# Moving a pair of row sums one stage later and a PSUM copy ahead of an exponential in a fused attention and mixture-of-experts kernel

## The chip, the cores and the metric

The kernel runs as one program on all 8 cores of one Trainium2 chip, each core on its own 256 of the 2048 tokens. The metric is the device time in microseconds (us) of the slowest core, lower being better.

## The reference

A layer in two halves, all in fp32. `_layernorm` subtracts the mean and divides by sqrt(variance + 1e-5), with no learned scale.

```python
# x: (2, 1024, 128), 16 heads of 64, one shared key/value head of 64
q  = (ln(x) @ Wq) * 64 ** -0.5                 # 16 heads
kv = concat([null_kv, ln(x) @ Wkv])            # 1025 keys, the values are the same rows
attn = softmax(where(causal, q @ kv.T, -max))
x = x + ln((attn @ kv) @ Wout)
# experts: 8 of width 352, the 2 best of a softmax gate, and a shared one of width 192
y = sum_e comb[:, e] * (silu(h @ w1[e]) * (h @ w3[e])) @ w2[e] + shared(h)   # h = ln(x)
x = x + ln(y)
```

## The kernel before, in words

The order of work is written out by hand: each engine has one program (a block per engine), and semaphores (`wait_ge`, `then_inc`) tie them together. An engine works through its own program in the order written.

**Quads and steps.** The 16 heads are treated as four quads q = 0 to 3 of four heads. A quad's scores are made transposed, keys down the partitions and 4 x 256 query columns across, in steps. Quad 0 has six steps, s = 0 to 5; quads 1 and 2 have five each (s = 6 to 10 and 11 to 15), whose first has key tile 0 alone; quad 3 has six. Of a step:

- TensorE `score(s)` (lines 814 to 877): a high-part and a low-part matmul for each piece (L839, L843), then a mask matmul (L869), into one of two pairs of PSUM banks `scores`. At the first step of a quad all high parts come first, and then, past quad 0, the previous quad's last `weigh` is placed according to the branch at lines 1040 to 1045: for s = 6, `weigh(5)` stands between the high and the low parts.
- ScalarE takes the exponential (lines 655 to 673): of key tile 0 into `psums` (L664), which serves as the running sum for the denominator, of the others into `probs` (L671).
- GpSimd adds the others onto `psums` (`add_up`, L421). It also makes low parts of the expert weights (`low_experts`, `wu_lo`, L482) in between.
- TensorE `weigh(s)` (lines 883 to 906) multiplies by the values and accumulates the heads in one PSUM bank, `o_ps` (L897, edge keys L904), for all steps of the quad. Its last matmul raises `av_done`.

**The heads copy.** `o_ps` holds one quad. `take_heads` (L603) on ScalarE copies it to `o_sb`, waiting for `av_done`, and raises `o_copied`; the first `weigh` of the next quad waits for `o_copied` (line 888) and for `probs_ready` of its own step (line 885). In quad 1 that is `weigh(6)`. ScalarE's work just before that step is a copy of the gate selector, `sel` (L687).

**The row maxima of the next quad.** While a quad q is weighed, the row maxima of quad q + 1 are made: 14 units, each a matmul (L796) into one of three rotating PSUM banks `misc`, reduced by VectorE (`maxima`: L1204 with the mask, followed by a small accumulator read, or L1208 without). A unit's matmul waits until VectorE is done with the unit three uses earlier (`take`, line 759). TensorE's order at a quad's first step is: next step's scores, units 0 and 1, the quad's first `weigh`, units 2, 3 and 4, scores again. Unit 4 reuses the bank of unit 1. The units of a stage are counted here from 0 and named u0, u1 and so on.

**VectorE's program** for stages q = 0, 1, 2 is the loop at lines 1326 to 1350: the units in TensorE's order, the low parts of the queries (`low_queries`, L1193, which ends stage 0), the turned maxima spread over `q_hi` (L1229), and at the end of stages 1 and 2 `normalize_quad(q - 1)` (L1237, L1239, L1242, L1253), which writes `heads_out` from `o_sb` and the reciprocal denominators. Two sums stand at the beginning of stage q = 1: the output weights' row sums `w_sum` (L1330) and the tokens' row sums `x_sum` (L1332). `w_sum` is first used at L1370 and `x_sum` at L697 and L1371, all after the three stages.

Of the kernel before, what the change touches and what calls it, by code (L numbers as in the profile page):

```python
# [61 lines left out]
def sandwich_layer(nc, x_own, x_keys, wq, wide_f, wide_b, wout, w_up, sw2, w2, select, out):  # L62
# [55 lines left out]
    def total(parts):  # L118
        return sum(QH * (t1 - t0) for _, t0, t1 in parts)

    def others(s):

        return [part for part in steps[s][1] if part[0]]
# [6 lines left out]
    def edge_groups(s):  # L130

        q = steps[s][0]
        if s == start[q + 1] - 1:
            return (KB // 2, KB) if q == QUADS - 1 else (0, KB)
        return (0, KB // 2) if s == LQ + BLOCK_STEPS - 1 else None
# [37 lines left out]
    def fill_of(q):  # L173
        if q == QUADS - 1:
            return {0: [("den", q - 1, 0)]}
        made, count = {}, 0
        for pos, kinds in (FILL if q else FIRST_FILL).items():
            made[pos] = []
            for kind in kinds:
                if kind == "den":  # L180
                    if q > 0:
                        made[pos].append(("den", q - 1, 0))
                elif kind == "q":
                    if q + 2 < QUADS:
                        made[pos].append(("q", q + 2, 0))
                else:
                    made[pos].append((kind, q + 1, count if kind == "max" else 1))
                    count += kind == "max"
        assert count == U
        return made  # L190
# [21 lines left out]
    with ExitStack() as ctx:  # L212
        def sb(name, shape, dt=F32):
            return ctx.enter_context(nc.sbuf_tensor(name, shape, dt))

        def sem(name):
            return ctx.enter_context(nc.semaphore(name))
# [33 lines left out]
        o_sb = sb("o_sb", [P, 2, HALF])  # L251
# [41 lines left out]
        o_ps = ctx.enter_context(nc.psum_tensor("o_ps", [P, CH], F32))  # L293
# [25 lines left out]
        av_done, o_copied, summed, sums_ready = sem("av_done"), sem("o_copied"), sem("summed"), sem("sums_ready")  # L319
# [26 lines left out]
        def step_cols(s):  # L346
            return scores[:, s % 2, :, :].rearrange("p b n -> p (b n)")
# [203 lines left out]
        def _(act):  # L551
# [22 lines left out]
            def high_queries(q):  # L574

                bank = pairs_of(query_bank(q))
                act.wait_ge(q_filled, q + 1)
                if q == 0:
                    act.wait_ge(rows_cleared, 1)
                for odd in range(2 if q else 1):  # L580
                    act.activation(queries_of(rounded_queries(q), q, odd)[0:DH], bank[odd * DH:(odd + 1) * DH], ACT.Copy
                                   ).then_inc(q_high, 1)

            def high_experts(c):
                act.wait_ge(up_loaded[c], 16)
                act.activation(wu_hi[:, :, chunk(c)], wu_raw[:, c % NRAW, :, :], ACT.Copy).then_inc(up_high, 1)  # L586

            def high_down(n):

                if n == 0:  # L590
                    act.wait_ge(down_loaded, DOWN_LOADS)

                    act.wait_ge(q_filled, QUADS)
                i0, i1 = DOWN_CUT[n]
                rows = PIECES[i0][1]
                act.activation(down_hi[0:rows, i0:i1, :], down_w[0:rows, i0:i1, :], ACT.Copy).then_inc(down_high, 1)

            def take_heads(q, src, dst):

                if q >= 2:  # L600

                    act.wait_ge(o_done, q - 1)
                act.activation(dst, src, ACT.Copy).then_inc(o_copied, 1)  # L603
# [50 lines left out]

            for s, (q, parts) in enumerate(steps):
                pos, first = place[s], 0
                act.wait_ge(scores_ready, s + 1)
                if parts[0][0] == 0:
                    _, t0, t1 = parts[0]
                    if q >= 2 and t0 == 0:  # L660

                        act.wait_ge(den_filled, q - 1)
                    first = QH * (t1 - t0)
                    done = act.activation(psums[:, q % 2, QH * t0:QH * t1], step_cols(s)[:, 0:first], ACT.Exp)  # L664
                if others(s):
                    if step_no[s] >= NPB:

                        old = slot_step[step_no[s] - NPB]
                        act.wait_ge(av_done, old + 1)
                        act.wait_ge(summed, sums_after[old])  # L670
                    done = act.activation(probs[:, step_no[s] % NPB, 0:total(parts) - first],  # L671
                                          step_cols(s)[:, first:total(parts)], ACT.Exp)
                done.then_inc(probs_ready, 1)
                if edge_groups(s):
                    e0, e1 = (QH * g for g in edge_groups(s))
                    act.activation(probs_edge[:, q % 2, e0:e1],
                                   step_cols(s)[0:KB, total(parts):total(parts) + e1 - e0], ACT.Exp
                                   ).then_inc(edge_ready, 1)
                if pos == 0 and q:
                    act.wait_ge(av_done, s)  # L680
                    take_heads(q - 1, o_ps[:], o_sb[:, (q - 1) % 2, :])
                for kind, of, _ in fill_of(q).get(pos - 1, []):
                    if kind == "q":
                        high_queries(of)
                if s == SEL_AT:
                    act.wait_ge(sel_loaded, 16)
                    act.activation(sel[:].rearrange("e g n -> e (g n)"), sel_raw, ACT.Copy).then_inc(sel_ready, 1)  # L687
                for c in HIGH_AT.get(s, ()):
                    high_experts(c)
                for n in DOWN_AT.get(s, ()):  # L690
                    high_down(n)
                if s == BLOCK_STEPS - 1:
                    high_queries(1)
# [476 lines left out]
        def _(dve):  # L1170
            links = [0]

            def link(ins):

                links[0] += 1
                ins.then_inc(vec, 1)
                dve.wait_ge(vec, links[0])
# [10 lines left out]
            def low_queries(q):  # L1188
                bank = pairs_of(query_bank(q))
                for odd in range(2):  # L1190
                    part = queries_of(q_split, q, odd)
                    dve.wait_ge(q_high, 2 * q + odd + 1)
                    dve.tensor_tensor(part[DH:P], bank[odd * DH:(odd + 1) * DH], part[0:DH].bitcast(F32),  # L1193
                                      ALU.subtract).then_inc(q_low, 1)
# [15 lines left out]
            def whole_maxima(q, groups=slice(0, KB), n=U):  # L1210
                dve.wait_ge(unit_max, U * q + n)
                if q or groups.start:

                    dve.wait_ge(mt_filled, q + 1 if q else 1)
                dve.tensor_reduce(m_all[:, groups], m_part[:, groups, :], AX_X, ALU.max).then_inc(m_ready, 1)
# [40 lines left out]
            def normalize_quad(q):  # L1256
                normalize(q, misc[:, use_no["den", q, 0] % MB, :], slice(0, HALF), slice(2 * q, 2 * q + 2),
                          slice(0, TOK), o_sb[:, q % 2, :], True)
# [65 lines left out]
            spread_rows(0, 1)  # L1324
            low_queries(1)
            for q in range(QUADS - 1):
                if q == 1:

                    dve.wait_ge(wout_loaded, 16)
                    link(dve.tensor_reduce(w_sum[:], wout_sb[:], AX_X, ALU.add))  # L1330
                    dve.wait_ge(own_loaded, 16)
                    dve.tensor_reduce(x_sum[:], x_sb[:], AX_X, ALU.add).then_inc(x_summed, 1)  # L1332
                    dve.wait_ge(x_summed, 1)
                work = [use for pos, made in sorted(fill_of(q).items()) for use in made]
                for use in [use for use in work if use[0] == ("den" if q else "q")]:

                    work.remove(use)
                    work.append(use)
                for kind, of, i in work:
                    if kind == "q":  # L1340
                        low_queries(of)
                    elif kind == "max":
                        maxima(of, i)
                        if i == U - 1:
                            whole_maxima(of)
                    elif kind == "mt":
                        for half in range(2):
                            spread_rows(of, half)
                    elif kind == "den":
                        normalize_quad(of)  # L1350
# [171 lines left out]
```

## Time and profile before

| | us |
|---|---|
| median of 3 runs | 125.67 (125.36 to 126.33) |
| the profiled execution's own time | 125.27 |
| its span, slowest core (core 7) | 123.5 |
| spans of all eight cores | 122.4 to 123.5 |

The span runs from a core's first to its last instruction; the time has some 1.8 us around it. All rows are of core 7. Times within a trace count from the span's start.

### The profile page before, as it was taken

The page shows a single profiled execution, that of the slowest core. Times are in us where ns is not written, and L with a number is a line of the kernel's source. Part 1 is how long each engine was busy: PE and PEld are TensorE (multiplying, and loading weights), DVE is VectorE, ACT ScalarE, POOL GpSimd, SP SyncE. Part 2 cuts the span into 40 slices and gives each one's busy share as a digit, 9 for nine tenths or more (in the row PEclk, how much of TensorE's full clock was granted, in tenths as well). Part 3 has the DMA queues.
Part 4 walks back from the last instruction along what each step waited for, and adds up shares of the span by engine and source line. Part 5 has one row for each costly group of instructions (what it writes and reads, how often), then busy time and mean ns, then how long its engine had stood idle before and what let it go on. Part 6 is the DMA issues. An engine that isn't in the chain of part 4 may idle for free.

```text
span 123.5 us, 2357 instructions; the slowest of 8 cores (122.4 to 123.5 us)
## 1 busy us (share of the span) xinstructions
PE 115.1 (93%) x795; PEld 82.9 (67%) x795; DVE 91.7 (74%) x251; ACT 77.4 (63%) x166; POOL 79.7 (65%) x82
## 2 busy tenths in 40 slices
PE   6998999999999889899998999999899999999960
PEld 2346667676855755366664576787499999998940
DVE  5695598887869866766868994685558499999913
ACT  4066895838389481258764533275857999965681
POOL 7012970698999999934989367086360899957700
PEclk9999999999999999999999999999999999999998
DMA  2899999248122350400000000000000000000001
GB/s 83 207 221 299 224 321 358 114 126 186 23 42 90 55 155 0 88 0 5 0 0 0 0 0 5 3 0 0 0 5 0 0 0 0 5 3 0 0 0 43
DMA packets 4463, 8.21 MB, mean 67 GB/s; under 512 B 412, under 2 KB 3676, under 8 KB 4324
## 3 DMA queue, kind: packets, MB, share of 16 engines
q1 hardware_dynamic: 4452, 8.07, 24.1%
q8 instruction: 6, 0.10, 0.3%
q14 instruction: 5, 0.04, 0.1%
HBM read 7.15 MB, written 0.13 MB: 59 GB/s over the span
## 4 chain that ended last, share of the span: by engine, by line
PE 69%; POOL 12%; issue 7%; ACT 5%; DVE 4%; POOLq 1%; DVEq 0%
PE o_ps L897 12%; POOL probs L547 12%; PE misc L796 10%; PE misc L954 8%; PE scores L843 7%; PE scores L839 6%; PE scores L1114 4%; PE misc L897 3%; PE misc L810 2%; PE misc L781 2%; PE scores L954 2%; PE misc L945 2%; PE scores L869 1%; PE misc L804 1%; DVE q_split L1193 1%
## 5 line engine op out<-in xcount | busy, mean ns | idle before, releaser
L421 POOL TENSOR_TENSOR psums<-psums,probs 128x512 f32<-128x512 f32 (+6 forms) x27 | 29.9, 1108 | 9.0 <-ACT probs L671 3.6
L671 ACT ACTIVATE probs<-scores 128x512 f32<-128x512 f32 (+3 forms) x20 | 15.3, 769 | 14.6 <-PE scores L869 6.4
L547 POOL TENSOR_TENSOR probs<-probs,comb_wide 128x256 f32<-128x256 f32 x22 | 18.4, 869 | 6.6 <-ACT comb_wide L742 4.5
L1204 DVE CUSTOM_DVE_ANT_0 misc<-misc,wideb_sb 128x258 f32<-128x258 f32 (+2 forms) x32 | 14.6, 470 | 4.8 <-PE misc L796 4.6
L482 POOL TENSOR_TENSOR wu_lo<-wu_raw,wu_hi 128x752 fp32r<-128x752 f32 x8 | 14.2, 1788 | 3.4 <-ACT wu_hi L586 3.4
L1420 DVE TENSOR_TENSOR q_split<-probs,q_hi 128x256 fp32r<-128x256 f32 (+1 forms) x24 | 15.3, 658 | 0.8 <-ACT q_hi L730 0.8
L839 PE MATMUL scores<-q_split,keys_both 128*128 128x512 f32 (+3 forms) x48 | 15.7, 358 | 0.0
L1208 DVE TENSOR_REDUCE m_part<-misc 128x1 f32<-128x384 f32 (+2 forms) x24 | 13.0, 554 | 3.3 <-PE misc L796 3.2
L843 PE MATMUL scores<-q_hi,keys_both 128*128 128x512 f32 (+3 forms) x48 | 14.9, 353 | 0.0
L897 PE MATMUL o_ps<-probs,v_sb 128*64 128x256 f32 (+6 forms) x108 | 12.0, 352 | 0.0
L796 PE MATMUL misc<-keys_both,q_split 128*128 128x258 f32 (+5 forms) x42 | 11.5, 362 | 0.5 <-DVE q_split L1193 0.5
L730 ACT ACTIVATE q_hi<-probs 128x256 fp32r<-128x256 f32 (+1 forms) x24 | 9.4, 414 | 2.6 <-POOL probs L547 2.6
L664 ACT ACTIVATE psums<-scores 128x512 f32<-128x512 f32 (+1 forms) x6 | 4.4, 740 | 10.3 <-PE scores L869 6.4
L954 PE MATMUL misc<-key_scale 128*128 128x512 bf16 x31 | 9.7, 482 | 1.0 <-POOL eps_sb L471 1.0
L843 PEld LDWEIGHTS scores<-q_hi,keys_both 128*128 128x128 f32 x48 | 8.8, 188 | 2.6 <-issue 1.6
L1414 DVE TENSOR_TENSOR probs<-xk_sb,scores 128x256 f32<-128x256 f32 (+1 forms) x23 | 9.2, 410 | 1.4 <-ACT xk_sb L719 1.4
L1114 PE MATMUL scores<-xo_hi,wu_hi 128*128 128x256 f32 (+1 forms) x46 | 9.6, 289 | 0.6 <-DVE xo_hi L1386 0.4
L897 PEld LDWEIGHTS o_ps<-probs,v_sb 128*64 128x64 f32 x108 | 6.5, 136 | 4.9 <-issue 3.0
L839 PEld LDWEIGHTS scores<-q_split,keys_both 128*128 128x128 f32 x48 | 8.7, 189 | 1.5 <-issue 0.4
L796 PEld LDWEIGHTS misc<-keys_both,q_split 128*128 128x128 f32 x42 | 6.7, 189 | 4.2 <-issue 2.4
L719 ACT ACTIVATE xk_sb<-scores 128x256 f32<-128x256 f32 (+1 forms) x23 | 8.5, 379 | 1.3 <-DVE probs L1414 0.5
L1114 PE MATMUL scores<-xo_hi,wu_lo 128*128 128x256 f32 (+1 forms) x46 | 9.1, 280 | 0.0
(195 smaller groups left out, 262.2 us busy)
## 6 DMA issues: line engine op xcount, KB each, us to landing
wu_raw<-w_up SPq DMA_DIRECT2D x8, 376.0 KB, 6.8
down_w<-w SPq DMA_DIRECT2D x1, 1408.0 KB, 13.0
q_hi<-q_split SPq DMA_DIRECT2D x3, 256.0 KB, 5.2
wout_sb<-wout SPq DMA_DIRECT2D x1, 512.0 KB, 9.8
heads_out<-select SPq DMA_DIRECT2D x1, 504.0 KB
psums<-wq SPq DMA_DIRECT2D x1, 384.0 KB, 6.3
xk_sb<-x_keys SPq DMA_DIRECT2D x2, 128.0 KB, 3.2
xk_sb<-x_keys SPq DMA_DIRECT2D x1, 256.0 KB, 4.5
```

The source lines that it names most:

```text
L421: eng.tensor_tensor(acc, acc, probs[:, step_no[s] % NPB, off:off + w], ALU.add).then_inc(summed, 1)
L482: pool.tensor_tensor(wu_lo[:, :, chunk(c)], wu_raw[:, c % NRAW, :, :], wu_hi[:, :, chunk(c)].bitcast(F32), ALU.subtract).then_inc(up_low, 1)
L547: pool.tensor_tensor(hidden[0:rows, i % NH, :], hidden[0:rows, i % NH, :], comb_wide[0:rows, gate, :], ALU.mult).then_inc(scaled, 1)
L671: done = act.activation(probs[:, step_no[s] % NPB, 0:total(parts) - first], step_cols(s)[:, first:total(parts)], ACT.Exp)
L796: mm = pe.matmul(bank[:, 0:n], queries_now[:, g * P:(g + 1) * P], k_hi[:, c0:c0 + n], start=True, stop=True)
L839: pe.matmul(dst, k_hi[:, kb * P:(kb + 1) * P], q_split[:, q % QB, cols], start=first, stop=False, skip_group_check=True)
L843: return pe.matmul(dst, k_lo[:, kb * P:(kb + 1) * P], q_hi[:, par, cols], start=False, stop=True, skip_group_check=True)
L897: mm = pe.matmul(bank[odd * DH:(odd + 1) * DH, dst], v_sb[:, kb, :], parity_of(src, odd), start=kb == 0 and (t0 == 0 or q == QUADS - 1), s ...
L954: pe.matmul(bank.rearrange("p (j n) -> p j n", j=CH // P), some, some.unsqueeze(1).broadcast_to([P, CH // P, P]), start=True, stop=True, s ...
L1114: mm = pe.matmul(up_bank(i)[0:rows, m, :], weights[:, m, c0:c0 + rows], tokens[:], start=m == 0 and weights is wu_hi and tokens is xo_hi, ...
L1204: dve.tensor_tensor_reduce(out=bank, in0=bank, in1=maskn[:, 3 * P + 2 - n:], scale=1.0, scalar=LOWEST, op0=ALU.add, op1=ALU.max, accum_out ...
L1420: dve.tensor_tensor(hidden_lo[0:rows, i % NHS, :], hidden[0:rows, i % NH, :], hidden_hi[0:rows, i % NHS, :].bitcast(F32), ALU.subtract).th ...
```

## The change

`take_heads` for quad 0 moves from behind the exponentials of step s = 6 to in front of them, with its wait for `av_done`. Quads 2 and 3 keep the old order. The two sums move on VectorE from the beginning of stage q = 1 to the beginning of stage q = 2, with their waits for the loads and for each other. Nothing is added or left out.

```diff
             for s, (q, parts) in enumerate(steps):
                 pos, first = place[s], 0
+                if pos == 0 and q == 1:
+                    act.wait_ge(av_done, s)
+                    take_heads(q - 1, o_ps[:], o_sb[:, (q - 1) % 2, :])
                 act.wait_ge(scores_ready, s + 1)
...
-                if pos == 0 and q:
+                if pos == 0 and q > 1:
                     act.wait_ge(av_done, s)
                     take_heads(q - 1, o_ps[:], o_sb[:, (q - 1) % 2, :])
...
             for q in range(QUADS - 1):
-                if q == 1:
+                if q == 2:
 
                     dve.wait_ge(wout_loaded, 16)
                     link(dve.tensor_reduce(w_sum[:], wout_sb[:], AX_X, ALU.add))
                     dve.wait_ge(own_loaded, 16)
                     dve.tensor_reduce(x_sum[:], x_sb[:], AX_X, ALU.add).then_inc(x_summed, 1)
                     dve.wait_ge(x_summed, 1)
```

## Rows read from the trace of the kernel before

**Rows 1.** The page, part 1: busy us (share of the span) and instructions of each engine.

```profile
PE 115.1 (93%) x795; PEld 82.9 (67%) x795; DVE 91.7 (74%) x251; ACT 77.4 (63%) x166; POOL 79.7 (65%) x82
```

**Rows 2.** The chain that ended last, in order of time: start us, us, what.

```profile
36.28 0.22 PE o_ps L904 x4
...
38.20 0.60 ACT o_sb L603
38.80 0.14 issue
```

**Rows 3.** Timeline of ScalarE: start us, us, line, shapes, count [idle before <-releaser].

```profile
35.07 1.69 ACT L687 ACTIVATE sel<-heads_out 72x1792 fp32r<-72x1792 f32 x1
37.27 1.03 ACT L664 ACTIVATE psums<-scores 128x1024 f32<-128x1024 f32 x1 [0.52 <-PE scores L869]
...
38.67 1.03 ACT L671 ACTIVATE probs<-scores 128x1024 f32<-128x1024 f32 x1
```

**Rows 4.** Timeline of TensorE's matmuls at the start of quad 1.

```profile
38.12 0.29 PE L869 MATMUL scores<-wideb_sb 128*128 128x128 bf16 x2
38.22 0.47 PE L796 MATMUL misc<-keys_both,q_split 128*128 128x130 f32 x2
38.93 1.08 PE L897 MATMUL o_ps<-psums,v_sb 128*64 128x512 f32 x4 [0.24 <-ACT o_sb L603]
39.94 0.79 PE L796 MATMUL misc<-keys_both,q_split 128*128 128x386 f32 x3
```

**Rows 5.** The same view at the start of quad 2.

```profile
55.58 0.47 PE L796 MATMUL misc<-keys_both,q_split 128*128 128x130 f32 x2
55.98 1.08 PE L897 MATMUL o_ps<-psums,v_sb 128*64 128x512 f32 x4
56.99 0.69 PE L796 MATMUL misc<-keys_both,q_split 128*128 128x386 f32 x3
```

**Rows 6.** Timeline of VectorE around the start of stage 1.

```profile
36.39 1.41 DVE L1193 TENSOR_TENSOR q_split<-misc,q_split 64x512 fp32r<-64x512 f32 x2
37.83 1.22 DVE L1330 TENSOR_REDUCE w_sum<-wout_sb 128x8 f32<-128x1024 f32 x1
39.09 0.42 DVE L1332 TENSOR_REDUCE x_sum<-x_sb 128x2 f32<-128x256 f32 x1
39.54 0.30 DVE L1204 CUSTOM_DVE_ANT_0 misc<-misc,wideb_sb 128x130 f32<-128x130 f32 x1
...
40.14 0.14 DVE L1204 DVE_READ_ACCUMULATOR2_ANT m_part<- 128x1 f32 x1
```

**Rows 7.** TensorE's weight loads (PEld) for u4, in stage 1 and in stage 2.

```profile
40.34 0.19 PEld L796 LDWEIGHTS misc<-keys_both,q_split 128*128 128x128 f32 x1
...
57.28 0.19 PEld L796 LDWEIGHTS misc<-keys_both,q_split 128*128 128x128 f32 x1
```

**Rows 8.** Timeline of VectorE around the start of stage 2.

```profile
53.99 0.69 DVE L1253 TENSOR_TENSOR heads_out<-o_sb,inv 128x512 f32<-128x512 f32 x1
55.92 0.30 DVE L1204 CUSTOM_DVE_ANT_0 misc<-misc,wideb_sb 128x130 f32<-128x130 f32 x1 [1.24 <-PE misc L796]
...
56.52 0.14 DVE L1204 DVE_READ_ACCUMULATOR2_ANT m_part<- 128x1 f32 x1
57.48 0.57 DVE L1204 CUSTOM_DVE_ANT_0 misc<-misc,wideb_sb 128x386 f32<-128x386 f32 x1 [0.81 <-PE misc L796]
```

**Rows 9.** Timeline of GpSimd: two additions, a low part, and its next addition.

```profile
27.82 0.72 POOL L421 TENSOR_TENSOR psums<-psums,probs 128x256 f32<-128x256 f32 x1 [0.17 <-POOL psums L421]
...
51.87 1.78 POOL L482 TENSOR_TENSOR wu_lo<-wu_raw,wu_hi 128x752 fp32r<-128x752 f32 x1
57.20 2.66 POOL L421 TENSOR_TENSOR psums<-psums,probs 128x896 f32<-128x896 f32 x2 [3.56 <-ACT probs L671]
...
73.60 0.98 POOL L421 TENSOR_TENSOR psums<-psums,probs 128x256 f32<-128x256 f32 x1 [0.17 <-PE o_ps L904]
```

**Rows 10.** Timeline of VectorE: the normalisation of quad 2's heads.

```profile
73.11 0.86 DVE L1253 TENSOR_TENSOR heads_out<-o_sb,inv 128x512 f32<-128x512 f32 x1
```

## The prediction

> **What bounds the kernel now.** I read the busy shares first. TensorE is busy 93% of the span, the next engine 74% [rows 1]. So the kernel ends earlier only if TensorE has less to do or waits less, and this change takes no work from it: all that there is to win are its waits. Next I read the chain that ended last around the start of quad 1, where both edits lie. It goes from quad 0's last edge matmuls through the exponential of s = 6 to the heads copy (38.20, 0.60 us) and after 0.14 us more to the next weighing [rows 2]. Then the timelines of each engine there, to see what the waiting engine could have done and what comes next, and the same places one quad later, where TensorE does not wait for the copy and so shows what the sequence takes on its own.
>
> Two waits of TensorE lie there.
>
> First wait, for the heads copy. In quad 1 units u0 and u1 start at 38.22 and the weighing at 38.93, 0.24 us of it recorded as idle and put down to the copy [rows 4]. In quad 2 the same two units are followed by the weighing after 55.98 - 55.58 = 0.40 us [rows 5]. Since matmuls overlap, starts are the better measure: the wait costs 0.71 - 0.40 = 0.31 us.
>
> Second wait, for VectorE's maxima. It is not shown as idle, since it hides in an overlapping group: the three units u2 to u4 take 0.79 us in quad 1 and 0.69 us in quad 2 [rows 4, 5]. The weight load of u4 shows it: it comes 57.28 - 56.99 = 0.29 us behind the start of u2 in stage 2, and 40.34 - 39.94 = 0.40 us in stage 1 [rows 4, 5, 7]. u4 reuses u1's bank, and u1's accumulator read ends at 40.14 + 0.14 = 40.28, 0.06 us ahead of that load [rows 6, 7]. So TensorE loses 0.11 us to VectorE, which is late because it spent 37.80 to 39.54 on the two sums [rows 6].
>
> **The heads copy moved forward (first edit).** What it needs is ready early: quad 0's last edge matmul ends at 36.28 + 0.22 = 36.50 in the chain [rows 2]. ScalarE is on the selector copy until 35.07 + 1.69 = 36.76, and then idle for 0.52 us until the scores of s = 6 are there at 37.27 [rows 3]. Two ScalarE instructions in a row start up to 0.10 us before the one ahead ends (38.20 against 37.27 + 1.03) [rows 2, 3], so the copy occupies 38.67 - 38.20 = 0.47 us of the engine, though it takes 0.60 [rows 2, 3]. In its new place it starts at 36.66 to 36.76 and ScalarE is free at about 37.13 to 37.26. The exponential then still starts at 37.27 and ends at 38.30. Nothing is added, the 0.47 us goes into the 0.52 us of idle time.
> What is queued behind the added wait on ScalarE are both exponentials of s = 6 and 7, but the wait was met 0.16 us or more before the engine comes to it. Behind the exponential the copy is gone, so that of s = 7 moves from 38.67 to about 38.36, where its scores are done (38.12 + 0.29 = 38.41 by the modelled end, [rows 3, 4]).
> What is late next for TensorE: the weighing needs the exponential at 38.30, and the hand-over cost 0.14 us after the copy [rows 2], so it could start at 38.44; TensorE itself comes to it at 38.22 + 0.40 = 38.62 [rows 4, 5]. TensorE's own order decides, with 0.18 us to spare, and the weighing starts 0.31 us earlier. Bounds: 0 if the exponential slips by the copy's whole 0.5 us, and 0.31, since the wait isn't longer.
>
> **The sums out of stage 1 (second edit, what it frees).** This edit is what lets the first one through. With the sums left in place u1's read would still end at 40.28 and u4's load still come at 40.34: all 0.31 us would turn into a longer wait for u4. With the sums gone VectorE is free from 37.80, u0 and u1 arrive at about 38.5, and their maxima are done near 39.3, far ahead of u4's load at 40.34 - 0.31 - 0.11 = 39.92. So TensorE gains 0.31 + 0.11 = 0.42 us by u4. After that VectorE waits for TensorE in both kernels and everything is a chain that starts from TensorE, so I carry the 0.42 us on unchanged.
>
> **The sums into stage 2 (what they cost there).** VectorE's normalisation ends at 53.99 + 0.69 = 54.68 and it then idles 1.24 us until u0 at 55.92 [rows 8]. The sums with their waits occupied 39.54 - 37.80 = 1.74 us [rows 6]. So u0 comes 1.74 - 1.24 = 0.50 us later against TensorE. From u0's start to the end of u1's read is 40.28 - 39.54 = 0.74 us when the two run without a gap [rows 6]. On the clock of before: the read ends at 54.68 + 1.74 + 0.74 = 57.16, plus 0.06 gives 57.22, and u4's load wants to go at 57.28 [rows 7, 8]. It just fits, with 0.06 us spare, and the cover is VectorE's own lead. If that cover is gone each 0.1 us costs 0.1 us. Behind it VectorE has another 0.81 us of idle time before u2 [rows 8], so the delay ends there: 57.16 is before 57.48. Bounds: nothing, and 0.50 us if TensorE had no tolerance at all.
>
> Beside it stands contention. The normalisation of quad 2's heads, two inputs in SBUF, took 0.86 us [rows 10] against 0.69 us for quad 0's, which met no GpSimd work [rows 8]; the GpSimd addition that overlapped it took 0.98 us against 0.72 us for one of its size [rows 9]. In the new kernel quad 0's normalisation comes at 53.99 - 0.42 = 53.57, while GpSimd's low part still runs until 51.87 + 1.78 = 53.65, being bound by its own chain. So it can lose 0.08 us, at most the 0.17 us of the pair of rows; less the 0.06 us spare, TensorE loses 0.02 to 0.11 us. The sums themselves would run at 54.3 to 55.9 on the new clock, when GpSimd is idle (3.56 us before 57.20) [rows 9].
> On that the Trainium skill, SBUF — State Buffer, section "Who interferes with whom", says that an instruction of VectorE with two SBUF inputs and one of GpSimd that reads SBUF exclude each other for their whole length, while a reduction never takes part. By it the normalisation would wait until 53.65, 0.08 us, and the sums would disturb nobody wherever they stand; the slower pair of rows 9 and 10 agrees with its first half.
>
> **Sum.** 0.31 + 0.11 - (0 to 0.11) = 0.31 to 0.42 us. I take 0.40. On the profiled execution that is 125.27 - 0.40 = 124.87. The median of before is 0.40 above its profiled execution; taken from the median it is 125.67 - 0.40 = 125.27, and I forecast 125.3. That is 0.3%, well below the 1% that a measurement of this kernel can tell from no change.
>
> **Rivals.**
> Nothing comes through. The gain at 38.9 is real but is eaten before the end: the exponential slips behind the copy, or a step that did not move with TensorE ends a wait later (GpSimd's chain in stage 1 is not shifted). For it: GpSimd is close to full there and ends its low part only 0.34 us before the normalisation. Against it: it idles 3.56 us right after, and 0.18 us of slack stands behind the exponential. Time 125.67, so 125.5 to 125.8.
> The sums stall stage 2 (slower). Place: u4's load in stage 2, waiting for u1's maximum. Price: what VectorE comes late beyond the 0.06 us of spare. It decides against the change from the point where VectorE is more than 0.06 + 0.42 = 0.48 us later than I worked out, for instance if the sums run longer there and the waits between them add up. At the 0.50 us bound on top of the normalisation's 0.17 us, that is 0.67 - 0.48 = 0.2 us slower: 125.9. Against it: both sums have fixed sizes, and their 1.74 us already contains their waits.
> A larger gain. VectorE starts stage 1 1.7 us earlier, and if the later waits in stage 1 (u5 before the next queries) also hung on it, TensorE would gain some 0.3 us more: 125.0. Against it: these follow a matmul, not VectorE's backlog.
> The change does nothing, because the copy isn't what TensorE waits for, is part of the first rival: the chain names the copy and 0.14 us stands between them.
>
> **Chances.** Forecast (0.3 to 0.45 us faster) 0.64; nothing comes through 0.15; slower through stage 2 0.07; larger gain 0.08; something unseen, of either sign 0.06. The runs of before spread from 125.36 to 126.33, so a median of as few can lie 0.3 to 0.4 us off. The forecast with that is 124.9 to 125.7; the range takes in the larger gain below and the slower case above: 124.7 to 126.0. Faster by over 1% (below 124.4) would need three times the waits that I found: 0.05. Slower by over 1% (above 126.9): 0.03. Within 1%: 0.92.
>
> **What would show it.** On the changed trace, less the same offset for all: the copy right behind the selector copy, before the exponential of s = 6, which starts no later than before; u0 to the weighing 0.40 us instead of 0.71; u2 to u4's load 0.29 instead of 0.40; VectorE with the two sums behind quad 0's normalisation and hardly any idle time between; u4's load in stage 2 at 0.29 to 0.40 us behind u2. Wrong would be: a wait of that weighing for `probs`, u4's load in stage 2 over 0.4 us behind u2, or a distance from quad 1's to quad 3's scores that differs from before by more than 0.1 us.

## The result and the profile after

| | before | after |
|---|---|---|
| median of 20 runs, us | 125.56 (124.94 to 126.39) | 125.11 (124.62 to 126.16) |
| ratio after / before, 95% interval | | 0.9964 (0.9948 to 0.998) |
| profiled execution: span, slowest core, us | 123.5 | 123.3 |

The change saves 0.45 us, by the interval 0.25 to 0.65 us. The forecast was 0.40, from 125.67 to 125.3.

Line numbers behind the first added lines are 3 higher after the edit (L839 is now L842, L897 L900, L1253 L1256), and the slowest core is now core 5. Spans differ from core to core by over 1 us, so I compare a piece of the chain that lies on the same work in all kernels: from quad 1's turned maxima at the end of stage 0 (TensorE, L804) to the first squares of the tail (ScalarE, L559). First its two ends in the chain before, then after:

```profile
34.72 0.31 PE misc L804 x2
...
83.95 0.38 ACT squares L559 x2
```

```profile
34.70 0.31 PE misc L807 x2
...
83.54 0.38 ACT squares L559 x2
```

That is 83.95 - 34.72 = 49.23 us before and 83.54 - 34.70 = 48.84 us after: 0.39 us shorter. On the eight cores the same piece takes 49.23 to 49.26 us before and 48.81 to 48.85 us after, so the difference is well outside what cores differ by. Where the 0.39 us come from is seen in three timelines of the changed kernel. ScalarE, against [rows 3]:

```profile
35.05 1.69 ACT L690 ACTIVATE sel<-heads_out 72x1792 fp32r<-72x1792 f32 x1
36.76 0.60 ACT L603 ACTIVATE o_sb<-o_ps 128x512 f32<-128x512 f32 x1
37.26 1.03 ACT L667 ACTIVATE psums<-scores 128x1024 f32<-128x1024 f32 x1
38.43 1.02 ACT L674 ACTIVATE probs<-scores 128x1024 f32<-128x1024 f32 x1
```

The heads copy lies in what was idle time, and the exponential behind it starts at 37.26, where it started at 37.27. TensorE's matmuls, first at the start of quad 1, then of quad 2, against [rows 4, 5]:

```profile
38.20 0.47 PE L799 MATMUL misc<-keys_both,q_split 128*128 128x130 f32 x2
38.61 1.08 PE L900 MATMUL o_ps<-psums,v_sb 128*64 128x512 f32 x4
39.62 0.68 PE L799 MATMUL misc<-keys_both,q_split 128*128 128x386 f32 x3
...
55.17 0.47 PE L799 MATMUL misc<-keys_both,q_split 128*128 128x130 f32 x2
55.58 1.08 PE L900 MATMUL o_ps<-psums,v_sb 128*64 128x512 f32 x4
56.59 0.68 PE L799 MATMUL misc<-keys_both,q_split 128*128 128x386 f32 x3
```

From u0 to the weighing it is now 0.41 us instead of 0.71, and the group of u2 to u4 takes 0.68 instead of 0.79. In quad 2 both are as they were (0.41 and 0.68 us, 0.40 and 0.69 before). VectorE around the start of stage 2, against [rows 8]:

```profile
53.57 0.69 DVE L1256 TENSOR_TENSOR heads_out<-o_sb,inv 128x512 f32<-128x512 f32 x1
54.18 1.21 DVE L1333 TENSOR_REDUCE w_sum<-wout_sb 128x8 f32<-128x1024 f32 x1
55.43 0.42 DVE L1335 TENSOR_REDUCE x_sum<-x_sb 128x2 f32<-128x256 f32 x1
55.88 0.30 DVE L1207 CUSTOM_DVE_ANT_0 misc<-misc,wideb_sb 128x130 f32<-128x130 f32 x1
...
56.49 0.14 DVE L1207 DVE_READ_ACCUMULATOR2_ANT m_part<- 128x1 f32 x1
57.07 0.57 DVE L1207 CUSTOM_DVE_ANT_0 misc<-misc,wideb_sb 128x386 f32<-128x386 f32 x1 [0.44 <-PE misc L799]
```

The sums fill the idle time, u1's read ends at 56.49 + 0.14 = 56.63, and VectorE still idles 0.44 us before u2. TensorE's weight loads for u2, u3 and u4 at that place are one row:

```profile
56.59 0.47 PEld L799 LDWEIGHTS misc<-keys_both,q_split 128*128 128x128 f32 x3 [0.81 <-issue]
```

They end at 57.06, and one load takes 0.19 us [rows 7], so u4's starts at 56.87, 0.28 us behind u2 (0.29 before). Between u1's read and the load of u4 that waited for it lay 0.06 us in stage 1 [rows 6, 7]; with them 56.63 becomes 56.69, and 56.87 - 56.69 = 0.18 us are spare.

### The profile page after: what moved, and what is told of

Same layout as the page of the kernel before. It is cut to its first block, busy times and chain, and to the rows that moved or that the text cites. A ratio compares the mean times of both kernels' runs of the same rounds, so it can differ in the third digit from the quotient of the medians.

```text
span 123.3 us, 2357 instructions; the slowest of 8 cores (121.9 to 123.3 us)
## 1 busy us (share of the span) xinstructions
PE 114.8 (93%) x795; PEld 82.9 (67%) x795; DVE 91.1 (74%) x251; ACT 77.6 (63%) x166; POOL 79.8 (65%) x82
## 4 chain that ended last, share of the span: by engine, by line
PE 70%; POOL 12%; issue 6%; ACT 5%; DVE 4%; POOLq 1%; DVEq 0%
PE o_ps L900 12%; POOL probs L547 12%; PE misc L799 10%; PE misc L957 8%; PE scores L846 7%; PE scores L842 7%; PE scores L1117 4%; PE misc L900 3%; PE misc L813 2%; PE misc L784 2%; PE scores L957 2%; PE misc L948 2%; PE scores L872 2%; PE misc L807 1%; DVE q_split L1196 1%
## 5 line engine op out<-in xcount | busy, mean ns | idle before, releaser
L842 PE MATMUL scores<-q_split,keys_both 128*128 128x512 f32 (+3 forms) x48 | 15.7, 358 | 0.0
L900 PE MATMUL o_ps<-probs,v_sb 128*64 128x256 f32 (+6 forms) x108 | 12.0, 351 | 0.0
L900 PEld LDWEIGHTS o_ps<-probs,v_sb 128*64 128x64 f32 x108 | 6.5, 136 | 4.9 <-issue 3.0
L842 PEld LDWEIGHTS scores<-q_split,keys_both 128*128 128x128 f32 x48 | 8.7, 189 | 1.5 <-issue 0.4
L1117 PE MATMUL scores<-xo_lo,wu_hi 128*128 128x256 f32 (+1 forms) x46 | 9.1, 279 | 0.0
```

Source lines behind the costliest of these rows:

```text
L842: pe.matmul(dst, k_hi[:, kb * P:(kb + 1) * P], q_split[:, q % QB, cols], start=first, stop=False, skip_group_check=True)
L900: mm = pe.matmul(bank[odd * DH:(odd + 1) * DH, dst], v_sb[:, kb, :], parity_of(src, odd), start=kb == 0 and (t0 == 0 or q == QUADS - 1), s ...
L1117: mm = pe.matmul(up_bank(i)[0:rows, m, :], weights[:, m, c0:c0 + rows], tokens[:], start=m == 0 and weights is wu_hi and tokens is xo_hi, ...
```

## Experiments

Every kernel below was timed in five rounds beside the kernel before. "Chain" is the piece defined above.

| kernel | chain, us | to stage 1's turned maxima | ratio to before (95%) |
|---|---|---|---|
| before | 49.23 | 15.73 | 1 |
| changed kernel | 48.84 | 15.34 | 0.9964 (0.9948 to 0.998) |
| changed kernel, repeated | 48.83 | 15.34 | 0.9976 (0.9964 to 0.9988) |
| copy alone | 49.22 | 15.73 | 0.9988 (0.996 to 1.0016) |
| sums alone | 49.13 | 15.64 | 0.9997 (0.9965 to 1.0029) |
| sums behind the stages | 49.86 | 15.33 | 1.0031 (1.0005 to 1.0058) |
| output-weight sum twice | 49.90 | 15.33 | 1.0045 (1.0017 to 1.0072) |
| copy first in all quads | 49.16 | 15.33 | 1.0 (0.998 to 1.002) |
| low part over the normalisation | 48.84 | 15.34 | 0.9962 (0.9948 to 0.9976) |
| two units ahead | 48.62 | 14.61 | 0.9947 (0.9926 to 0.9968) |
| two ahead, queries early | 48.58 | 15.04 | 0.9952 (0.9935 to 0.9968) |
| two ahead, low part apart | 48.12 | 14.63 | 0.9928 (0.9905 to 0.9952) |
| one ahead, queries early | 48.64 | 14.72 | 0.9953 (0.9937 to 0.9968) |
| one ahead, queries early, apart | 48.21 | 14.71 | 0.9927 (0.9914 to 0.994) |

The third column is the same chain up to the turned maxima at the end of stage 1 (50.45 - 34.72 before). What a kernel gains there and lacks in the second column it lost after stage 1. Times of 0.1 us are told apart by the chain alone; the ratios of the timed runs are too wide for that. The table has the slowest core; over the eight cores of one kernel the chain varies by 0.06 us or less, except with two units ahead (48.56 to 48.67 us) and two ahead, queries early (48.56 to 48.65).

**The copy alone.** The heads copy in front, the sums left in stage 1:

```diff
             for q in range(QUADS - 1):
-                if q == 2:
+                if q == 1:
```

> The heads copy of quad 0 in front, the two sums left in stage 1. Theory (the waits are coupled): the weighing of s = 6 starts 0.40 us behind u0, 0.31 us earlier than before, but u1's maximum is still read only at 40.28, so the weight load of u4 stays at about 40.34 and nothing is left from there on: median within 0.05 us of the kernel before. Rival (the two edits add up): u4's load moves to about 40.03 and the kernel is 0.31 us faster than before.

The chain is 49.22 us, 0.01 under before. TensorE's matmuls, then its weight load for u4:

```profile
38.47 0.48 PE L799 MATMUL misc<-keys_both,q_split 128*128 128x130 f32 x2
38.88 1.08 PE L900 MATMUL o_ps<-psums,v_sb 128*64 128x512 f32 x4
39.89 1.09 PE L799 MATMUL misc<-keys_both,q_split 128*128 128x386 f32 x3
```

```profile
40.59 0.19 PEld L799 LDWEIGHTS misc<-keys_both,q_split 128*128 128x128 f32 x1 [0.20 <-DVE m_part L1207]
```

The weighing does come 0.41 us behind u0, but u2 to u4 take 1.09 us instead of 0.79. All of these 0.30 us stand in front of the loads of u3 and u4, and now the trace names VectorE as the one waited for. On before's clock (this trace is 0.25 later) the load is at 40.34, where it was. The waits are coupled: removing one alone lengthens the other.

**The sums alone.** The old order on ScalarE, the sums in stage 2 (the first two hunks of the change undone).

> The two sums in stage 2, the heads copy left behind the exponentials. Theory: the weighing of s = 6 starts at 38.93 as before, u4's load comes 0.29 us behind u2 instead of 0.40: 0.11 us faster than before, no more. Rival (VectorE's backlog was what counted, the copy is incidental): the whole 0.4 us of the changed kernel.

The chain is 49.13 us, 0.10 shorter, and the weighing waits for the copy as before:

```profile
38.90 0.47 PE L796 MATMUL misc<-keys_both,q_split 128*128 128x130 f32 x2
39.61 1.08 PE L897 MATMUL o_ps<-psums,v_sb 128*64 128x512 f32 x4 [0.24 <-ACT o_sb L603]
```

So the two edits are worth 0.01 and 0.10 us alone and 0.39 together.

**The output-weight sum twice.** The cover in stage 2 taken away by a known amount, in the changed kernel:

```diff
                     link(dve.tensor_reduce(w_sum[:], wout_sb[:], AX_X, ALU.add))
+                    link(dve.tensor_reduce(w_sum[:], wout_sb[:], AX_X, ALU.add))
```

> The changed kernel with the sum over the output weights made twice in stage 2, so that VectorE is 1.25 us later at u0. Theory: the end of u1's read has 0.18 us to spare in the changed kernel (56.63 + 0.06 against a load of u4 near 56.87), so u4's load comes 1.25 - 0.18 = 1.07 us later behind u2, about 1.35 us instead of 0.28, and the kernel is 1.07 us slower than the changed one, 0.65 us slower than before. Rival (VectorE's later idle time of 0.44 us ahead of u2 takes some of it back, or TensorE catches up): 0.6 us or less slower than the changed kernel.

The chain is 49.90 us, 1.06 longer than the changed kernel's and 0.67 longer than before, against 1.07 and 0.65 expected. TensorE's weight loads for u2, u3 and u4:

```profile
57.15 0.19 PEld L799 LDWEIGHTS misc<-keys_both,q_split 128*128 128x128 f32 x1 [0.81 <-issue]
58.13 0.19 PEld L799 LDWEIGHTS misc<-keys_both,q_split 128*128 128x128 f32 x1 [0.79 <-DVE m_part L1207]
58.51 0.19 PEld L799 LDWEIGHTS misc<-keys_both,q_split 128*128 128x128 f32 x1 [0.20 <-DVE m_part L1207]
```

u4's load is 1.36 us behind u2's. The slower rival is thus a real mechanism with the price that it was given: at this size, what VectorE comes late beyond 0.18 us costs TensorE the same time.

**The sums behind the stages.** They stand just ahead of `reciprocals`, where their results are first used.

> The changed kernel with the two sums behind all three stages, just ahead of where they are used. Theory (the sums cost TensorE nothing in stage 2): u4's load in stage 2 comes 0.28 to 0.29 us behind u2 in both, and the time is that of the changed kernel within 0.1 us, 0.4 us below before; VectorE has 0.6 us to spare before the projection. Rival (stage 2 pays some of it): up to 0.1 us faster than the changed kernel.

Stage 2 gains nothing (u2 to u4 take 0.68 us), as the theory has it, but the chain is 0.63 us longer than before and 1.02 us longer than the changed kernel's, where I had expected the changed kernel's time. I missed what waits further down: the sums push VectorE's work with two SBUF inputs onto GpSimd's. VectorE in the changed kernel, then VectorE and GpSimd in this one:

```profile
70.22 0.41 DVE L1269 SCALAR_TENSOR_TENSOR x_rest<-x_sum,x_sb 128x256 f32<-128x256 f32 x1
...
72.72 0.85 DVE L1256 TENSOR_TENSOR heads_out<-o_sb,inv 128x512 f32<-128x512 f32 x1
```


```profile
72.06 1.23 DVE L1269 SCALAR_TENSOR_TENSOR x_rest<-x_sum,x_sb 128x256 f32<-128x256 f32 x1
...
75.51 1.28 DVE L1256 TENSOR_TENSOR heads_out<-o_sb,inv 128x512 f32<-128x512 f32 x1
```

```profile
71.60 2.01 POOL L421 TENSOR_TENSOR psums<-psums,probs 128x384 f32<-128x384 f32 x2 [2.85 <-issue]
73.78 0.73 POOL L421 TENSOR_TENSOR psums<-psums,probs 128x256 f32<-128x256 f32 x1 [0.17 <-ACT probs L674]
74.47 1.78 POOL L482 TENSOR_TENSOR wu_lo<-wu_raw,wu_hi 128x752 fp32r<-128x752 f32 x1
```

`x_rest` takes 1.23 us instead of 0.41, the small instruction behind it 0.37 instead of 0.23, the normalisation 1.28 instead of 0.85: together 1.39 us. In the changed kernel the projection starts at 75.81, 2.24 us behind the normalisation's end, of which 0.14 us are the hand-over; of the 2.10 us left the sums take 1.69. So VectorE is 1.39 - 0.41 = 0.98 us late, and TensorE's projection is recorded as idle for 1.00 us until the normalisation is done. Without the collisions the sums would have fitted.

**The copy first in all quads.**

```diff
-                if pos == 0 and q == 1:
+                if pos == 0 and q:
...
-                if pos == 0 and q > 1:
-                    act.wait_ge(av_done, s)
-                    take_heads(q - 1, o_ps[:], o_sb[:, (q - 1) % 2, :])
```

> The changed kernel with the heads copy in front of the exponentials in quads 1, 2 and 3. In quads 2 and 3 the last weighing of the quad before stands behind the scores of the next step, so the copy has to wait with the exponentials queued behind it. Theory (a wait ahead pays only where it is met): at s = 11 the exponential starts at about 54.6 instead of 52.4 and ends at 55.7, the weighing then at 55.8 instead of 55.6, and that of s = 12 is late too: 0.2 us or more slower than the changed kernel for each of the two quads, 0.3 to 1.0 in all. Rival (the order of copy and exponential does not matter, TensorE has other work): the same time as the changed kernel.

The chain is 49.16 us, 0.32 longer than the changed kernel's. ScalarE in quad 2:

```profile
54.28 0.60 ACT L603 ACTIVATE o_sb<-o_ps 128x512 f32<-128x512 f32 x1 [4.47 <-PE o_ps L904]
54.78 1.02 ACT L667 ACTIVATE psums<-scores 128x1024 f32<-128x1024 f32 x1
```

The exponential, ready since TensorE's mask matmul at 52.34, stands behind the copy's wait until 54.78. From u0 to the weighing it is then 0.50 us in quad 2 instead of 0.41; the other 0.2 us are lost in quad 3. The theory holds, at the lower end of the 0.3 to 1.0 us that I gave, and quad 2's share is less than half of the 0.2 us expected.

**The low part over the normalisation.** What GpSimd and VectorE do to each other, without a risk for TensorE:

```diff
                 if s in LOW_ON_POOL:
+                    if s == 10:
+                        pool.wait_ge(inv_ready, 1)
                     low_experts(LOW_ON_POOL[s])
```

> The changed kernel with GpSimd's low part that ran at 51.9 to 53.7 held back until the reciprocals of quad 0 are spread, so that it lies over the whole normalisation of quad 0 (two inputs in SBUF) and the beginning of the sum over the output weights (a reduction). Theory A (from the pair 0.86 and 0.98 us against 0.69 and 0.72): the normalisation takes 0.15 us or more longer than 0.69, the sum 1.21 as before, and the kernel stays within 0.1 us of the changed one, as 0.18 us is to spare. Theory B (exclusive for the whole instruction, by the order of their starts): one of the two waits for the other, the normalisation ends up to 1.8 us later or the low part starts only behind it. Theory C (only additions of two streams collide): both keep their lengths, 0.69 and 1.79.

VectorE's row, then GpSimd's:

```profile
53.77 0.69 DVE L1258 TENSOR_TENSOR heads_out<-o_sb,inv 128x512 f32<-128x512 f32 x1
54.38 1.21 DVE L1335 TENSOR_REDUCE w_sum<-wout_sb 128x8 f32<-128x1024 f32 x1
```

```profile
53.81 2.33 POOL L482 TENSOR_TENSOR wu_lo<-wu_raw,wu_hi 128x752 fp32r<-128x752 f32 x1 [1.71 <-DVE inv L1247]
```

Neither 0.15 us for both (A) nor nothing (C), but B: the normalisation, which started 0.04 us ahead, kept its 0.69 us, and the low part took 0.54 us more than 1.79. It is recorded as starting at once and taking longer, not as starting later. The reduction took 1.21 us with the low part running over all of it. The chain is the changed kernel's.

**Two units ahead.** The longest idle piece of TensorE left in stage 1 is 0.51 us before u10, whose bank waits for VectorE's low queries:

```diff
-                ahead = UNITS_AHEAD if 0 < q < QUADS - 1 and pos == 2 else 2
+                ahead = UNITS_AHEAD if q == 2 and pos == 2 else 2
```

> The changed kernel with TensorE making two instead of three units ahead of the weighing of s = 7 and 8 in stage 1, so that u10, whose bank waits for the low parts of quad 3's queries, comes behind it. Theory: the 0.51 us of idle time ahead of u10 at 45.36 is filled by the weighing, u10 to u12 come right behind it, and VectorE, idle for 0.95 us before u11, keeps up: 0.3 to 0.5 us faster than the changed kernel, 0.7 to 0.9 faster than before. Rival (VectorE gets u10 late and the turned maxima at 50.0 wait by as much): no gain.

At the end of stage 1 it is 15.34 - 14.61 = 0.73 us ahead of the changed kernel, at the end of the chain only 0.22, less than the 0.3 to 0.5 us that I had expected. VectorE, GpSimd and TensorE's loads of u2 and u4, a fence each:

```profile
52.98 1.41 DVE L1256 TENSOR_TENSOR heads_out<-o_sb,inv 128x512 f32<-128x512 f32 x1
```

```profile
52.05 1.79 POOL L482 TENSOR_TENSOR wu_lo<-wu_raw,wu_hi 128x752 fp32r<-128x752 f32 x1
```

```profile
55.98 0.19 PEld L799 LDWEIGHTS misc<-keys_both,q_split 128*128 128x128 f32 x1 [0.81 <-issue]
...
56.80 0.19 PEld L799 LDWEIGHTS misc<-keys_both,q_split 128*128 128x128 f32 x1 [0.20 <-DVE m_part L1207]
```

The normalisation now comes while the low part has 0.86 us to go, and takes 0.72 us longer. Less the 0.18 us of spare that is 0.54 us, and u4's load comes 56.80 - 55.98 = 0.82 us behind u2 instead of 0.28. This is the collision that the prediction had bounded at 0.17 us.

**Two ahead, queries early** (in addition `FILL[1]` as two units, the queries, one unit, VectorE's order kept):

> As the kernel with two units ahead, and quad 3's queries one unit earlier in stage 1 on TensorE (ahead of u7; VectorE keeps its order), so that their bank waits for u4 instead of u5. Theory: the 0.34 us of idle time ahead of the queries at 42.25 goes too: another 0.3 us, 1.0 to 1.2 us faster than before. Rival (ScalarE, busy with the exponential of s = 8 until 42.4, or VectorE takes it back): as the kernel with two units ahead alone.

The rival's number is right: chain 48.58, the same as with two units ahead within what the cores differ by. The wait before the queries is gone, but u9 now reuses their bank and waits 0.71 us for VectorE, so that stage 1 ends 0.43 us later than with two units ahead (15.04 against 14.61). Stage 2 gives that back: the normalisation comes later against the low part and takes only 0.94 us, and u4's load comes 0.34 us behind u2 instead of 0.82. That the two chains agree is chance.

**The low part apart.** Two units ahead, and GpSimd's low part behind the normalisation:

```diff
                 if s in LOW_ON_POOL:
+                    if s == 10:
+                        pool.wait_ge(o_done, 1)
```

> The changed kernel once more, as the measure for the three others of this call. From quad 0's turned maxima to the first squares of the tail its chain takes 48.84 us against 49.23 before, and it is 0.4 us faster than before.

> As two units ahead, with GpSimd's low part of s = 10 held back until quad 0's heads are normalised. In the kernel with two units ahead TensorE was 0.73 us ahead of the changed kernel at the turned maxima of stage 1, and 0.22 us at the end, because the normalisation met the low part and took 1.41 us. Theory (the two exclude each other, and the 0.18 us of spare is all that hides it): the normalisation is 0.69 us again, u4's load in stage 2 comes 0.29 us behind u2, the chain is 0.7 us shorter than the changed kernel's, about 48.1 us, 1.1 us faster than before. Rival (the 0.5 us go elsewhere in stage 2): as without the hold, 48.6 us.

```profile
53.97 0.69 DVE L1258 TENSOR_TENSOR heads_out<-o_sb,inv 128x512 f32<-128x512 f32 x1
```

The chain named in the first of these two expectations is the one defined above; its turned maxima are quad 1's. The repeat of the changed kernel gave 48.83 us, and this one 48.12: 0.71 us less, as the theory has it. It is 1.11 us shorter than before, ratio 0.9928 (0.9905 to 0.9952), and beats both kernels.

**One ahead, queries early, without and with the hold.** `ahead` is 1 in stage 1, queries as above.

> Queries one unit earlier and one unit ahead of the weighing in stage 1, with nothing held back. Theory: TensorE gains about 0.3 us more in stage 1 than with two units ahead, and loses all of it in stage 2, since the normalisation now lies wholly over the low part and VectorE's lateness at u1 grows by as much: chain 48.4 to 48.7 us, as with two units ahead. Rival (the collision has a fixed price of 0.7 us): 0.3 us better than two units ahead.

> The same with the low part held back behind the normalisation. Theory: the gains of stage 1 come through, chain 47.7 to 48.1 us, 1.1 to 1.5 us (about 1%) faster than before. Rival (VectorE becomes the bound of stage 1, its maxima ending late): no better than two units ahead with the hold, 48.1 us.

Without the hold the chain is 48.64, inside the 48.4 to 48.7 that I gave, but by luck: the further 0.3 us of stage 1, which stage 2 was to take back, never came (14.72 against 14.61). The normalisation took 1.31 us. With 1.41 and 0.94 us in the two kernels above, that speaks against the rival of a fixed price: the price goes with the overlap. With the hold the chain is 48.21, outside the 47.7 to 48.1 that I gave. Here too the 0.3 us in stage 1 did not come (14.71 against 14.63), since the units pile up behind the weighing and u12 waits 0.43 us for VectorE: here the rival, VectorE as the bound of stage 1, is right.

## Why the prediction was right, point by point

- *The copy fits into ScalarE's idle time.* Shown by the rows: 36.76 to 37.26 between selector copy and exponential.
- *First wait 0.31 us.* It was 0.71 - 0.41 = 0.30 us. The copy alone shows that it is this wait, and that it moves to u4 in full.
- *Second wait 0.11 us, and without the sums' move the first edit gives nothing.* The group of units is 0.11 us shorter; alone 0.10 and 0.01 us on the chain.
- *The exponential of s = 7 at about 38.36, 0.3 us earlier.* It started at 38.43 instead of 38.67, 0.24 us earlier. The chain shows no cost of it.
- *Stage 2 hides the sums with 0.06 us of spare.* Right in kind, the spare was 0.18 us. From the normalisation's end to u0 it is 55.88 - 54.26 = 1.62 us, not 1.74: a sum behind that instruction starts 0.08 us before its end, where behind the low queries it started 0.03 us after it [rows 6].
- *Contention 0.02 to 0.11 us.* This term was mis-sized: the normalisation took 0.69 us although the low part was recorded for 0.12 us more (GpSimd's 51.90 + 1.79 = 53.69 against 53.57). The bound of 0.17 us for a longer overlap was wrong as well. I took it from [rows 9, 10], as if the normalisation and the addition at 73.60 had slowed each other. GpSimd's row ahead of that addition, in the kernel before, tells it otherwise:

```profile
71.88 1.55 POOL L421 TENSOR_TENSOR psums<-psums,probs 128x384 f32<-128x384 f32 x2 [2.87 <-issue]
```

These additions end at 73.43, 0.32 us after the normalisation started at 73.11, and it took 0.17 us longer. It ends at 73.97, 0.37 us after the addition at 73.60 started, and that took 0.26 us longer. Each waited for the one ahead of it. With the 0.86 us of overlap in the kernel with two units ahead the price is 0.72 us. It did not matter in this change only because the normalisation came no earlier.

In all seven overlaps measured the recorded delay is 0.11 to 0.15 us shorter than the recorded overlap: 0.54 of 0.65, 0.72 of 0.86, 0.59 of 0.74, 0.62 of 0.76, 0.25 of 0.39, 0.17 of 0.32 and 0.26 of 0.37. That also fits the 0.12 us that cost nothing. The Trainium skill, SBUF — State Buffer, "Who interferes with whom", has the rule that whoever issues first holds the shared ports for the whole instruction, and that a reduction takes no part. The runs agree in both orders of start and for the reduction.

- *Sum 0.31 to 0.42, taken as 0.40.* The chain gave 0.39 and 0.40, the timed runs 0.45. That it is so close is in part luck: I took off 0.02 us for a contention that did not occur, and the two waits brought 0.39 us by the end of stage 1, where I had counted 0.42. From there to the end of the chain it is 33.50 us in both kernels, so "carried on unchanged" is right.
- *Rivals.* The slower one did not happen in this change, but `w_sum` made twice showed its mechanism. Its example in the prediction is worked out wrongly: it takes the 0.06 us of spare off a bound that assumed no spare; 0.67 - 0.42 = 0.25 us slower would follow. The larger gain did not happen either: TensorE's wait ahead of the next queries is 0.34 us in the changed kernel and was 0.36 before.
- *What a measurement can tell.* I put 0.3% well below the 1% that could be told from no change. With 20 runs of each kernel the interval is 0.9948 to 0.998, so 0.36% was told.

## What to carry to other kernels

A wait on a recycled bank can hide inside a group of overlapping matmuls: compare the start of the weight load with the same place one round later. Where two engines are late by nearly the same amount, look for both, since moving one alone shows nothing. Before moving work into an idle stretch, work out the spare of whatever comes after it, and see which instructions of VectorE and GpSimd the shift brings side by side: here 0.7 us earlier on TensorE was worth 0.2 us until the two were held apart.

## What the hardware showed that I had not expected

An elementwise instruction of VectorE with both inputs in SBUF (128x512) and GpSimd's 128x752 subtraction do not share, they take turns: 1.41 us instead of 0.69 when GpSimd was first, 2.33 instead of 1.79 when VectorE was, while the one that was first kept its length. An overlap of 0.12 us cost nothing. The 256-wide `x_rest` took three times as long, 1.23 instead of 0.41 us, beside GpSimd's additions.
